# One dense projection per layer spread to 32-row groups, maxima subtracted in the key scores' banks, GpSimd's passes and TensorE's zeros placed anew

### What does this kernel compute?

```python
x = x + tanh(g_xattn[0]) * attention0(layernorm(x), ctx)      # segment mask, causal within the last 64 tokens
x = x + tanh(g_ffn[0])   * fp6_linear(layernorm(x))           # x and weight rounded to fp6 in blocks of 32, then x @ w.T + b
x = x + tanh(g_xattn[1]) * attention1(layernorm(x), ctx, side, mask)   # a bias per key, masked keys left out
x = x + tanh(g_ffn[1])   * moe(layernorm(x))                  # 8 experts 128 -> 512 -> 128, top 2 weighted, own layer norm

def attention(xq, ctx):           # H = 16 heads, d = 8
    q, k, v = heads(xq @ Wq + bq), heads(ctx @ Wk + bk), heads(ctx @ Wv + bv)
    scores = einsum('hqd,hkd->hqk', q, k) * d ** -0.5         # then mask or bias
    return heads_joined(softmax(scores) @ v) @ Wo + bo
```

### Which lines change?

It keeps the algorithm and changes how it is laid out:

- Projections: keys and queries of a layer are projected once, densely (128 features), and split into high and low parts once. Constant 0/1 matrices then spread them to the four stack tiles by 32-row matmuls.
- Maxima: VectorE reduces two heads (two PSUM banks) at once. Instead of rows added to the query stack, a matmul with the maxima as a broadcast left side and a negated identity adds minus the maximum into the bank that holds the head's key scores. ScalarE takes the exponential per head.
- Masks and biases: GpSimd's causal masking of P is replaced by a matmul into the key bank; layer 1's key bias is carried in two stack rows; output biases come from a one-row matmul, and GpSimd's scaled biases and sums with the residual go.
- fp6: the chain starts from x minus the mean, and the root enters at the scale.
- GpSimd: three of w1's four low parts come before the layer norm of the fp6 layer, the rest after the second attention's normalisation; its waits change accordingly.
- Zeros: placed by a larger table, also behind each pair of steps of the fp6 chain.
- Loads: the order changes, and two loads are issued by ScalarE's queue.

```diff
-WARM = {'load': 18, 'ctx': 0, 'x': 3, 'q0': 0, 'on': (4, 6), 'fp6': 32, 'lny': 16, 'lnz': 17, 'x3': 3, 'last': 2}
+WARM = {"load": 24, "ctx": 4, "keys": 5, "x": 5, "spread": 3, "first": (9, 9), "on": (4, 4), "onT": 3,
+        "stats": 5, "root": 4, "chain": 1, "ffn": 3, "norm": 3, "qproj": 4, "x3": 3, "last": 2}
...
+            def spread(kind, part, l, t):
+                dst, r = bank((KBANK[l] if kind == "k" else QBANK)[t], 0, S), slice(32 * t, 32 * t + 32)
+                src = (high if part == "hi" else low)[kind]
+                return pe.matmul(dst, spread_w[r, SPREAD.index(f"{kind}_{part}")], src[r], start=False, stop=part == "lo")
...
+            def scores(l, query_unit, key_unit):
+                queries = [2 * query_unit, 2 * query_unit + 1] if query_unit is not None else []
+                keys = [2 * key_unit, 2 * key_unit + 1] if key_unit is not None else []
...
+                for n in range(2):
+                    for k in range(2):
+                        if k < len(queries):
+                            last = query_scores(l, queries[k], n)
...
+                        if k < len(keys):
+                            if n == 0:
+                                key_bank_free(l, keys[k])
+                            key_scores(l, keys[k], n)
...
+            def subtract(l, m):
+                dst = bank(key_bank(m))
+                left = [mxp[:, qt, m:m + 1].to_broadcast([128, 128]) for qt in range(2)]
+                if l == 0:
+                    pe.matmul(dst[:, 0:128], left[0], neg_eye, start=False, stop=False, skip_group_check=True)
+                    pe.matmul(dst[:, 128:320], left[1], minus[:, 0:192], start=False, stop=False, skip_group_check=True)
+                    last = pe.matmul(dst[0:SEG, 192:192 + SEG], causal_b[:], eye_b[:, 0:SEG], start=False, stop=True, skip_group_check=True)
+                else:
+                    for qt in range(2):
+                        last = pe.matmul(dst.rearrange("p (k q) -> p k q", k=2)[:, :, qt * 128:qt * 128 + 128], left[qt],
+                                         minus[:, 64:320].rearrange("p (k q) -> p k q", k=2), start=False, stop=qt == 1, skip_group_check=True)
+                last.then_inc(s[f"sub{l}_ps"], 1)
...
+                for n in range(UNITS):
+                    pe.wait_ge(s[f"max{l}"], n + 1)
+                    for m in (2 * n, 2 * n + 1):
+                        subtract(l, m)
+                    t, kt = n // 2 - 1, n % 2
+                    if t >= 0:
...
+                        last = weigh(l, t, kt)
...
+                    if n + 1 < UNITS:
+                        scores(l, n + 2 if n + 2 < UNITS else None, n + 1)
...
-            keep_warm(WARM["fp6"], PV[:, 0:S])
...
+            pe.wait_ge(s["lnf_veps"], 1)
+            keep_warm(WARM["stats"])
+            for n in range(2, 2 * 11, 2):
+                pe.wait_ge(s["xd_step"], n)
+                keep_warm(WARM["chain"] + n % 4 // 2)
...
             hidden(0)
             hidden(1)
             expert_out(0)
+            hidden(2)
             pe.wait_ge(s["weights_sb"], 1)
...
+            def maxima(l, n):
+                dve.wait_ge(s[f"qscores{l}_ps"], n + 1)
+                two_banks, heads = B[:, query_bank(2 * n):query_bank(2 * n) + 2], slice(2 * n, 2 * n + 2)
...
-            norm("lnf", x1)
-            dve.wait_ge(s["lnf_sb"], 2)
+            for qt in range(2):
+                done(dve.tensor_scalar(u1[:, qt], x1[:, qt], mv["lnf"][:, qt, 0:1], None, ALU.subtract))
...
+            for h in range(3):
+                low_part(w1l, w1raw, w1h, h, "w1h_sb", "w1l_sb")
             root("lnf")
-            pool.wait_ge(s["x1_sb"], 2)
-            for qt in range(2):
-                scaled_powers(qt * NB, "xd_sb")
-            with_bias(r1, x1, gfb, 5, "r1_sb")
-            low_part(w1l, w1raw, w1h, 0, "w1h_sb", "w1l_sb")
+            for qt in range(2):
+                scaled_powers(rounding_x, scales_x[3], qt * NB, "xd_sb", qt + 1)
             root("lny")
-            pool.wait_ge(s["x2_sb"], 2)
-            with_bias(r2, x2, gbo[1], 5, "r2_sb")
-            for h in (1, 2, 3):
-                low_part(w1l, w1raw, w1h, h, "w1h_sb", "w1l_sb")
+            pool.wait_ge(s["lny_sb"], 2)
+            low_part(w1l, w1raw, w1h, 3, "w1h_sb", "w1l_sb")
             for h in range(4):
-                if h >= 2:
...
                 low_part(w2l, w2raw, w2h, h, "w2h_sb", "w2l_sb")
```

More of the change, by code:

```diff
@@ L185, in columns_of, with query_bank, key_bank, features @@
             return (0, first) if kt == 0 else (first, first + q_range(l, 1)[1] - q_range(l, 1)[0])
[L187 to L201, removed]
+        def query_bank(m):
+            return 3 + m % 4
+        def key_bank(m):
+            return m % 3
+        def features(w):
+            return w[:, 0:NT * 128].rearrange("p (t i c) -> p t i c", t=NT, i=4)[:, :, :, 0:HD]
         def counted(eng, semaphore):
@@ L242, in _, with keep_warm @@
         def _(pe):
[L243 removed]
+            def keep_warm(n, dst=2):
                 for _ in range(n):
[L247 to L258 removed]
@@ L289, in query_scores @@
[L289 to L319, removed]
-                    column_ready("k", l, 1)
-                    column_ready("k", l, 3)
-                for kt in range(2):
-                    (a, z), (b, e) = q_range(l, kt), columns_of(l, kt)
-                    for i in (2 * u, 2 * u + 1):
-                        r = slice(32 * i, 32 * i + 32)
-                        last = pe.matmul(KS[:, i, b:e], ks[l][r, t, kt * 128:kt * 128 + 128], qs[l][r, t, a:z], start=True, stop=True)
-                last.then_inc(s[f"kscores{l}_ps"], 1)
@@ L329, in weigh @@
[L329 to L342 removed]
+                    pe.matmul(bank(dst, 0, S), zeros[:, 0:128], zeros[:], start=True, stop=True, skip_group_check=True)
@@ new lines, in spread, with values @@
+            def spread(kind, part, l, t):
+                dst, r = bank((KBANK[l] if kind == "k" else QBANK)[t], 0, S), slice(32 * t, 32 * t + 32)
+                src = (high if part == "hi" else low)[kind]
+                return pe.matmul(dst, spread_w[r, SPREAD.index(f"{kind}_{part}")], src[r], start=False, stop=part == "lo")
+            def values(l):
+                for kt in range(2):
+                    dst = bank(7, kt * 128, kt * 128 + 128)
+                    pe.matmul(dst, ones[:], c("bv")[0:1, 128 * l:128 * l + 128], start=True, stop=False)
+                    last = pe.matmul(dst, half(ctxT, kt), wkv[l][:, NT * 128:], start=False, stop=True)
+                last.then_inc(s[f"v{l}_ps"], 1)
@@ new lines, in query_scores, with query_mask @@
+            def query_scores(l, m, qt):
+                t, i = m // 4, m % 4
+                r, dst = slice(32 * i, 32 * i + 32), bank(query_bank(m))
+                a, nk = (qt * 128, 128 if qt == 0 else S) if l == 0 else (qt * S, S)
+                more = l == 0 and qt == 1
+                return pe.matmul(dst[:, a:a + nk], qs[l][r, t, qt * 128:qt * 128 + 128], ks[l][r, t, 0:nk],
+                                 start=True, stop=not more, skip_group_check=more)
+            def query_mask(m):
+                return pe.matmul(bank(query_bank(m))[:, S:S + SEG], eye_b[:], causal_b[:], start=False, stop=True, skip_group_check=True)
@@ new lines, in weigh, with attention @@
+            def weigh(l, t, kt, heads=range(4)):
+                (a, z), (b, e) = q_range(l, kt), columns_of(l, kt)
+                for i in heads:
+                    last = pe.matmul(WV[t // 2][32 * i:32 * i + 32, a:z], vst[:, kt, NT * i + t], P[:, t % 2, i, b:e],
+                                     start=kt == 0 and t % 2 == 0, stop=kt == 1 and t % 2 == 1, skip_group_check=True)
+                return last
+            def attention(l, between):
+                pe.wait_ge(s[f"qst{l}_dve"], 1)
+                pe.wait_ge(s[f"kst{l}_act"], 1)
+                if l == 0:
+                    pe.wait_ge(s["made"], MADE["minus2"])
+                scores(l, 0, None)
+                pe.wait_ge(s[f"kst{l}_" + ("dve" if l == 0 else "act")], 1 if l == 0 else 2)
+                scores(l, 1, 0)
+                between()
+                for n in range(UNITS):
[4 more added lines that the diff above has]
+                    if t >= 0:
+                        if kt == 0:
+                            pe.wait_ge(s[f"exp{l}_sb"], 4 * t + 4)
+                        if t == 0 and kt == 0:
+                            pe.wait_ge(s[f"v{l}_sb"], 2)
+                        last = weigh(l, t, kt)
+                        if kt == 1:
+                            last.then_inc(s[f"weighed{l}_ps"], 1)
+                    if n + 1 < UNITS:
+                        scores(l, n + 2 if n + 2 < UNITS else None, n + 1)
+                turn_weighted(l, 0)
+                pe.wait_ge(s[f"exp{l}_sb"], H - 2)
+                for kt in range(2):
+                    weigh(l, NT - 1, kt, (0, 1))
+                for i in (2, 3):
```

(171 more changed lines are left out.)

648 lines of the change are left out of this document (274 added, 374 removed).

### What did one profiled run look like?

How to read it: one execution, slowest core, us unless ns; L and a number is a source line. 1 busy time by engine, 2 the same in 40 slices (tenths; PEclk the granted TensorE clock), 3 DMA queues, 4 the chain that set the end, 5 groups by cost and what they waited for, 6 DMA issues and landing times.

```text
span 138.1 us, 1995 instructions; the slowest of 8 cores (129.6 to 138.1 us)
## 1 busy us (share of the span) xinstructions
PE 119.8 (87%) x698; PEld 86.9 (63%) x698; DVE 74.7 (54%) x214; ACT 61.0 (44%) x119; POOL 49.0 (35%) x73
## 2 busy tenths in 40 slices
PE   6799999999999889949297799898869599999870
PEld 6764745666575456939174674533759499999850
DVE  2203432367661257986629773511548648876862
ACT  4233122338837226733153463753117387775500
POOL 5507300006831102904999960000044804222221
PEclk9999999999999999986868555556999999999997
DMA  4699999300000000000000000000000000000001
GB/s 70 188 250 280 280 365 318 138 0 2 5 0 0 5 0 2 0 0 2 0 0 0 0 0 5 0 0 0 5 0 0 2 0 5 0 0 0 0 0 38
DMA packets 2645, 6.77 MB, mean 49 GB/s; under 512 B 695, under 2 KB 1976, under 8 KB 2380
## 3 DMA queue, kind: packets, MB, share of 16 engines
q1 hardware_dynamic: 2636, 6.65, 16.3%
HBM read 6.52 MB, written 0.13 MB: 48 GB/s over the span
## 4 chain that ended last, share of the span: by engine, by line
PE 43%; issue 22%; POOL 19%; DVE 7%; DMA 3%; ACT 2%; SPq 1%; POOLq 1%; DVEq 0%; ACTq 0%
POOL w1l L949 7%; PE QB L299 6%; POOL w2l L949 5%; PE KS L265 3%; DMA cin<-in_ctx 3%; POOL rsel L1037 3%; PE QB L442 2%; PE KS L326 2%; PE PV L339 2%; PE QB L302 2%; PE KS L422 2%; PE KS L419 2%; PE KS L425 2%; PE MX L339 2%; PE QB L444 2%
## 5 line engine op out<-in xcount | busy, mean ns | idle before, releaser
L299 PE MATMUL QB<-stacks_sb 32*128 32x128 f32 (+1 forms) x64 | 21.7, 469 | 1.9 <-DVE mxp L723 1.5
L299 PEld LDWEIGHTS QB<-stacks_sb 32*128 32x128 f32 x64 | 14.0, 288 | 8.7 <-issue 3.5
L621 ACT ACTIVATE P<-KS,late 128x256 f32<-128x256 f32 x32 | 12.6, 478 | 5.4 <-PE KS L425 5.4
L591 ACT ACTIVATE P<-KS,ebc 128x512 f32<-128x512 f32 x16 | 10.0, 684 | 7.1 <-PE KS L326 7.0
L723 DVE TENSOR_REDUCE mxp<-QB 128x2 fp32r<-128x512 f32 x16 | 10.5, 689 | 4.0 <-PE QB L299 4.0
L326 PE MATMUL KS<-stacks_sb 32*128 32x256 f32 (+2 forms) x64 | 11.9, 453 | 0.0
L859 DVE TENSOR_TENSOR stacks_sb<-P,stacks_sb 128x512 fp32r<-128x512 f32 x16 | 11.1, 693 | 0.6
L247 PE MATMUL KS<-zeros 128*128 128x256 f32 x53 | 10.1, 347 | 1.2 <-DVE zeros L872 1.2
L720 DVE TENSOR_REDUCE mxp<-QB 128x1 fp32r<-128x128 f32 x16 | 4.7, 292 | 11.4 <-PE QB L302 10.7
L980 POOL TENSOR_SCALAR_AFFINE_SELECT P<-P 64x128 f32<-64x128 f32 x8 | 2.3, 289 | 22.2 <-ACT P L587 22.2
L442 PE MATMUL QB<-stacks_sb,w2h 128*128 128x256 f32 x32 | 9.7, 305 | 0.4 <-DVE stacks_sb L859 0.4
(11 more groups left out here) (216 smaller groups left out, 262.0 us busy)
## 6 DMA issues: line engine op xcount, KB each, us to landing
w1raw<-in_w SPq DMA_DIRECT2D x1, 2048.0 KB, 13.2
w2raw<-in_w SPq DMA_DIRECT2D x1, 2048.0 KB, 18.8
late<-in_late SPq DMA_DIRECT2D x1, 472.0 KB, 6.3
wkv<-in_kv SPq DMA_DIRECT2D x1, 320.0 KB, 5.7
wqo<-in_qo SPq DMA_DIRECT2D x1, 320.0 KB, 6.0
wkv<-in_kv SPq DMA_DIRECT2D x1, 192.0 KB, 4.5
wqo<-in_qo SPq DMA_DIRECT2D x1, 192.0 KB, 4.2
xin<-in_x SPq DMA_DIRECT2D x1, 128.0 KB, 2.1
```

The lines of the kernel that those rows point to most:

```text
L299: last = pe.matmul(dst[:, at:at + nk], qs[l][r, t, qt * 128:qt * 128 + 128], ks[l][r, t, 0:nk], start=True, stop=not causal, skip_group_ch ...
L621: act.activation(hr[:, e % 2, f], KS[:, 2 * (e % 2) + f // 2, (f % 2) * S:(f % 2) * S + S], ACT.Relu, bias=c("b1")[:, k:k + 1]).then_inc(s ...
```

### How long did it take before?

| what | before |
|---|---|
| median of 3 runs | 135.62 us (135.44 to 137.14) |
| the profiled execution, slowest core (core 2) | span 138.1 us |
| spans of the eight cores | 129.6 to 138.1 us |
| TensorE busy | 119.8 us (87%) |
| VectorE busy | 74.7 us (54%) |
| ScalarE busy | 61.0 us (44%) |
| GpSimd busy | 49.0 us (35%) |
| mean granted TensorE clock, core 2 | 0.895 |
| mean granted TensorE clock, die 0 / die 1 | 0.783 / 0.738 |

### Faster or slower?

Faster: a run takes 3.1% less time than it did.

The changed kernel took 131.96 us (median of 4, 131.32 to 132.99), the kernel before on the same chip 136.38 us (135.44 to 139.43). The ratio is 0.969, 95% interval 0.964 to 0.974: faster by 3.1%. The forecast was 122 us, 115 to 131. In some executions of either kernel the cores of one die lag; the ratio leaves these out, and read the same way the experiments stand at 122.72 us without layer 0's subtraction, 136.57 with the later zeros as before and 140.53 with the low parts back, beside 131.32 and 131.43 for the changed kernel, while without layer 0's zeros there is no such execution.

What follows compares the result with a forecast made beforehand. The prediction took TensorE's own work to bound the early part, VectorE's chain the part between layers, and priced layer 1's attention at the half clock. Gains of 4.5 + 4.6 + 1 + 3 + 0.5 = 13.6 us gave 122 us, range 115 to 131.

Steps and rivals of the forecast that it cites:

- 4.5 us less before x1: Layer 0 up to x1: denser projections and paired query scores, less the added subtractions, were to gain 4.5 us net.
- 6.9 us: Layer 0's projections: two dense ones replace eight padded matmuls of 1.15 us each, so 6.9 us were to leave.
- 8 us in all: Layer 0's loop: each head's own subtraction inside its key bank, estimated at 0.5 us, 8 us in all.
- 4.6 us of stretched passes and 1 us of chain between the layers: Between layers: moving w1's low parts saves about 2.1 and 2.5 us; first normalisation and root leaving the chain, 1 us.
- 3 us in layer 1's attention by the held clock: Layer 1's attention: zeros behind each chain step should hold the full clock, gaining 3 us with the subtractions added.
- 0.5 us in the expert stage: Expert stage: 0.5 us gained, its third hidden block now going ahead of the router's wait.
- The slower case: Both layers: subtractions 0.8 us a head, units wait for maxima, clock falls; loops grow 9 us each, 139 us; slower 0.06.

### Why was the prediction right in direction and wrong in size?

The main cause of the measured outcome: GpSimd's low parts of w1 no longer run beside VectorE's passes between the attentions. Moved alone in the old kernel, they bring it from 135.64 to 131.49 us, a ratio of 0.970 (0.960 to 0.979) where the whole change has 0.969; put back in the changed kernel, they cost 8.8 us and make it slower than the old one (140.78 us). The other parts of the change come to about nothing on the slowest core. Beside the old kernel with only those passes moved, the changed kernel's median core reaches x1 (the tokens after the first attention) 4.4 us later, the first maximum of layer 1 2.9 us later, x3 (after the second attention) 1.4 us earlier and the last pass 1.9 us earlier; the slowest core of each profile ends at about the same time (130.2 and 129.7 us). The largest single cost is the subtraction of layer 0's maxima: without its two matmuls a head the changed kernel took 125.41 us instead of 131.96.

Point by point, as the prediction put it:

- "4.5 us less before x1": this step failed, in sign. x1 came at 47.4 us on the median core instead of 43.0, which is 8.9 us worse than forecast, where the kernel's time missed the forecast gain of 13.6 us by 9.2. Three things were misjudged.
  - What goes was priced from rows of core 2, whose span of 138.1 us was longer than three of the old kernel's four measured times, and where a pair of projection matmuls took 1.15 us. That is a half-clock price. On core 0 of the old kernel the pair took 0.63 us, and on each core but core 2 at least six of the eight pairs ran before the clock fell. The "6.9 us" that leave are 3.8 at that price. (The 0.72 us for the scores of a head, also a half-clock price, is what the other cores paid too once their clock had fallen.)
  - What comes: two matmuls a head were to cost 8 us in all. Leaving them out brings x1 forward by 8.4 us (to 39.0), so that sum is about right, though the loop ran mostly at the half clock on seven of eight cores and paid 0.66 us a head. But the mask's matmul in the same bank, 0.2 us a head at that clock and 3 us in all, was left at nothing.
  - The sum has no term for the time up to the first maximum, which came 3.1 us later (12.0 to 15.1). The normalised x was ready only at 9.1 us instead of 4.8, because GpSimd's root for it stands behind a cast that waits for a late load.
  - An estimate from these rows: -4.5 + 3.1 + 3 + 3.1 is 4.7 us more, near the measured 4.4. The mask and the late load were not tried alone.
- "4.6 us of stretched passes and 1 us of chain between the layers": right in sum. x1 to layer 1's first maximum became 5.8 us shorter. It is split otherwise than said. The fp6 layer gave 2.1 us, because behind its freed pair 1.9 us go to zeros that TensorE still has to work off; with the low parts put back it grew by 0.3 us only. From x2 (after the fp6 layer) to the first maximum 3.7 us were won; the moved passes alone won 4.6 us there in the old kernel (10.9 to 6.3), so the new projection and spreads give back 0.9 (7.2).
- "3 us in layer 1's attention by the held clock": right in kind, 5.4 us on six cores, 0.2 on the other two, of which one sets the time. The clock is what parts them: core 0 stood at 0.50 from 65.2 to 82.3 us and took 25.8 us, core 1 only from 66.5 to 69.9 us and took 20.5. So at the half clock the new layout by itself is worth nothing there. With the later zeros placed as in the old kernel that attention took 23.1 us instead of 20.6, and the kernel 136.45 us.
- "0.5 us in the expert stage": it was 1.0 (32.2 to 31.2). Four old cores had a clock of 0.81 in it; no run parts that from the reordered block.
- The slower case named the right danger, subtractions of 0.8 us a head and a clock that falls. In layer 1, where no mask is added, the subtractions of two heads took 0.66 us at the full clock and 1.15 at the half (start to start). No unit of two heads waited for its maximum in layer 0: TensorE was busy 25.00 of 25 us. (Added to the forecast of 122 us, its two loops of 9 us make 140 us, not 139.)

Why GpSimd's pass stops VectorE's: in the old kernel a pair of VectorE's passes takes 2.57 us beside one GpSimd pass and 0.35 when that pass is moved, and in the changed kernel with the passes put back the normalising pair takes 4.65 us while GpSimd runs three passes of 2.3 us, each of VectorE's two ending with one of them. The old kernel's maxima of layer 1, which read PSUM, kept their 0.69 us while GpSimd made w2's low parts. The Trainium skill ("SBUF — State Buffer", Terms; "GPSIMD Engine Reference", Specifications) says that the two engines take turns at one port pair, held for a whole instruction, and that VectorE's passes with two SBUF inputs or in a two-port mode are the ones that meet it. By that, the trace agrees: the stretched ones are a pass with two SBUF inputs (2.90 us for the pair in the changed kernel with the passes put back) and passes from SBUF to SBUF with scalars (2.57, 3.05 and 4.65 us).

### What carries over to other kernels?

When a long GpSimd pass starts beside a chain of short VectorE passes in SBUF, move it first: that was worth as much here as all of a large rewrite. Look at what a moved load holds up: an engine's work in order behind it waits too, here the root of the first normalisation. Price a change with rows of more than one core, and price what goes and what comes at the clock of the stretch where each stands. Zeros that keep TensorE's clock up should be few enough to end before the work they wait for, counted at the half clock; and the slowest of eight cores is the one that missed the clock.

### What did the runs show of the hardware that was not expected?

- The recorded clock can read 1.00 where TensorE runs at half its pace. In the old kernel's profile core 2 reads 1.00 from the start to 61 us, but its projections of layer 0 are as long as those of core 0 after the fall to 0.50; from 50.62 us on they are short. Core 0, then core 2 (timeline, TensorE's rows):

```profile
6.61 0.70 PE L265 MATMUL KS<-ctxT,wkv 128*128 128x256 f32 x2
...
16.73 1.22 PE L265 MATMUL MX<-xnT,wqo 128*128 128x256 f32 x2
```
```profile
8.39 1.22 PE L265 MATMUL KS<-ctxT,wkv 128*128 128x256 f32 x2
...
50.62 0.70 PE L265 MATMUL KS<-ctxT,wkv 128*128 128x256 f32 x2
```

  A matmul's own length is the check. The Trainium skill ("TensorE: Matmul & The Clock Gate", Seeing it yourself) warns that the clock's events in a trace have been seen to be unreliable; this row agrees.
- The clock falls from 1.00 to 0.50 while TensorE has no idle time: on core 1 at 25.5 us, in a stretch from 15 to 40 us with TensorE busy for 25.00. In layer 0's loop it stood at 0.50 for most of the time on seven of eight cores with TensorE busy all through, and on the profiled cores 32 more full-size matmuls of zeros in that loop did not raise it; the eighth core kept 1.00 with the same program and ended 11 us ahead of the next. What decides it is left open.
- The clock came back near the end of layer 0, not at a fixed time: without the subtraction it was at 1.00 again by 37 us on six cores, with x1 at 39.0 us; with it, at 42 to 46 us on seven, with x1 at 47.4.
